# Four value-row buffers, first attention results in 256 rows, and grouped variances and spreading in the second output

## The edit

The value rows get four buffers in both projections. The first attention stores its result in 16 rows a head, with four stores in place of one, and its output product has two chunks; GpSimd adds the output's bias to x during the projection. In the second output the variances of each chunk go to 32 columns of the array of their own, and the spreading takes 32 rows of the array a chunk.

```diff
 class Projections:
-    def __init__(self, sc, mats, wv, vbias):
+    def __init__(self, sc, mats, wv, vbias, obias=None):
...
-            self.bias, self.vb = sc.sb("bias", [P, len(mats) * 2]), sc.sb("vb", [P, VC])
-            self.loads += [(self.bias[:], mats[0][1]), (self.vb[:], vbias.partition_broadcast(P))]
+            self.bias, self.vb, self.ob = sc.sb("bias", [P, len(mats) * 2]), sc.sb("vb", [P, VC]), sc.sb("ob", [P, H])
+            self.loads += [(self.bias[:], mats[0][1]), (self.vb[:], vbias.partition_broadcast(P)),
+                           (self.ob[:], obias.partition_broadcast(P))]
 def project_phase(...)
+    NV = 4
-        vs = sc.sb("vs", [P, 2, NHEAD, VW])
+        vs = sc.sb("vs", [P, NV, NHEAD, VW])
...
-                                 vs[:, t % 2].rearrange("p (g h) v -> p g (h v)", g=GV)).then_inc(s_vd[t % 2], 16)
+                                 vs[:, t % NV].rearrange("p (g h) v -> p g (h v)", g=GV)).then_inc(s_vd[t % NV], 16)
             @block.gpsimd
             def _(pool):
+                if vbias is not None:
+                    pool.wait_ge(s_w, 16 * nw)
+                    for n in range(NB):
+                        xb = x[:, n * TPB * H:(n + 1) * TPB * H].rearrange("p (t h) -> p t h", h=H)
+                        nc.gpsimd.tensor_tensor(xb, xb, pj.ob[:].unsqueeze(1).broadcast_to((P, TPB, H)), ALU.add)
...
-                    if t >= 2:
-                        dve.wait_ge(s_vd[u], 16 * (t // 2))
-                    src = psV[:, u, 0:VC].rearrange("p (h v) -> p h v", h=NHEAD)
+                    if t >= NV:
+                        dve.wait_ge(s_vd[u], 16 * (t // NV))
+                    src = psV[:, t % 2, 0:VC].rearrange("p (h v) -> p h v", h=NHEAD)
 attention_phase
-                        sp.dma_start(yT[ds(st * YR, YR), :], rec[:, s, :]).then_inc(s_yo[s], 16)
+                        for r in range(HV):
+                            sp.dma_start(yT[ds((st * HV + r) * DH, DH), :],
+                                         rec[r * VW:r * VW + DH, s, :]).then_inc(s_yo[s], 16)
 output_phase
-    NCH = NHEAD * VW // P
+    NCH = NHEAD * (VW if norm else DH) // P
...
-            sd = sc.sb("sd", [NHEAD, 2, BLK])
+            sd = sc.sb("sd", [P, 2, BLK])
-            psN = sc.ps("psN", [NHEAD, 2, BLK])
+            psN = sc.ps("psN", [P, 2, BLK])
...
-                        last = nc.tensor.matmul(psN[:, n % 2], C["hmean"][:, c * NHEAD:(c + 1) * NHEAD],
-                                                sq[:, n % 2, c, :], start=(c == 0), stop=(c == NCH - 1))
+                        last = nc.tensor.matmul(psN[c * VW:(c + 1) * VW, n % 2], C["hmean"],
+                                                sq[:, n % 2, c, :], start=True, stop=True)
...
-                            last = nc.tensor.matmul(psE[:, c, :], C["hspread"][0:NHEAD, c * P:(c + 1) * P],
-                                                    sd[:, n % 2], start=True, stop=True)
+                            own = slice(c * VW, (c + 1) * VW)
+                            last = nc.tensor.matmul(psE[:, c, :], C["hspread"][own, :],
+                                                    sd[own, n % 2], start=True, stop=True)
 lay_out
-    wo = np.zeros((NHEAD, VW, H), np.float32)
-    wo[:, :DH] = I["L0_attn_Wo"].T.reshape(NHEAD, DH, H)
-    wo[0, DH] = I["L0_attn_bo"]
-    D["L0_wo"] = by_chunk(wo.reshape(NHEAD * VW, H))
+    D["L0_wo"] = by_chunk(I["L0_attn_Wo"].T)
+    D["L0_bo"] = I["L0_attn_bo"]
```

More of the change, by code:

```diff
@@ L1101, in __init__, with project_phase @@
         if vbias is not None:
-            self.bias, self.vb = sc.sb("bias", [P, len(mats) * 2]), sc.sb("vb", [P, VC])
-            self.loads += [(self.bias[:], mats[0][1]), (self.vb[:], vbias.partition_broadcast(P))]
+            self.bias, self.vb, self.ob = sc.sb("bias", [P, len(mats) * 2]), sc.sb("vb", [P, VC]), sc.sb("ob", [P, H])
+            self.loads += [(self.bias[:], mats[0][1]), (self.vb[:], vbias.partition_broadcast(P)),
+                           (self.ob[:], obias.partition_broadcast(P))]
         self.loads += [(self.wv[:].rearrange("p (c v) -> p c v", c=HC), wv)]
-def project_phase(nc, name, D, xnT, pj, lv, vd, center, first_operands):
+def project_phase(nc, name, D, x, xnT, pj, lv, vd, center, first_operands):
     mats, vbias, VC, w, wv_sb, s_w = pj.mats, pj.vbias, pj.VC, pj.w, pj.wv, pj.s_w
@@ L1129, in project_phase @@
         s_out = [sc.sem(f"out{u}") for u in range(NL)]
-        s_vd = [sc.sem(f"vd{u}") for u in range(2)]
-        nw = nm + 1 + (2 if vbias is not None else 0)
+        s_vd = [sc.sem(f"vd{u}") for u in range(NV)]
+        nw = nm + 1 + (3 if vbias is not None else 0)
         units = [(m, half) for m in range(nm) for half in range(2)]
@@ L1159, in _ @@
                     sp.dma_start(vd[b * GV:(b + 1) * GV, :, kt * NHEAD // GV * VW:(kt + 1) * NHEAD // GV * VW].rearrange("g p c -> p g c"),
-                                 vs[:, t % 2].rearrange("p (g h) v -> p g (h v)", g=GV)).then_inc(s_vd[t % 2], 16)
+                                 vs[:, t % NV].rearrange("p (g h) v -> p g (h v)", g=GV)).then_inc(s_vd[t % NV], 16)
                 for u in range(NL):
                     sp.wait_ge(s_out[u], 16 * (NB * nu // NL))
-                for u in range(2):
-                    sp.wait_ge(s_vd[u], 16 * (NT // 2))
+                for u in range(NV):
+                    sp.wait_ge(s_vd[u], 16 * (NT // NV))
             @block.gpsimd
             def _(pool):
+                if vbias is not None:
[3 more added lines that the diff above has]
+                        nc.gpsimd.tensor_tensor(xb, xb, pj.ob[:].unsqueeze(1).broadcast_to((P, TPB, H)), ALU.add)
                 for u in range(NL):
@@ L1241, in _ @@
                 for t in range(NT):
-                    u = t % 2
+                    u = t % NV
                     dve.wait_ge(s_vm, t + 1)
-                    if t >= 2:
-                        dve.wait_ge(s_vd[u], 16 * (t // 2))
-                    src = psV[:, u, 0:VC].rearrange("p (h v) -> p h v", h=NHEAD)
+                    if t >= NV:
+                        dve.wait_ge(s_vd[u], 16 * (t // NV))
+                    src = psV[:, t % 2, 0:VC].rearrange("p (h v) -> p h v", h=NHEAD)
                     if center:
@@ L1497, in inverses_in @@
                     if not two and not (isinstance(use, int) and use == 0):
-                        sp.wait_ge(s_yo[s], 16 * use)
+                        sp.wait_ge(s_yo[s], 16 * HV * use)
                     sp.wait_ge(s_rd[s], 16 * (use + 1))
@@ L1533, in _ @@
                 for u in range(2):
-                    sp.wait_ge(s_yo[u], 16 * (steps * QB // 2 if two else steps // 2))
+                    sp.wait_ge(s_yo[u], 16 * (steps * QB // 2 if two else steps // 2 * HV))
             @block.gpsimd
@@ L1855, in body @@
                     after(act, s_ex, n, 2, n)
-                    nc.scalar.activation(sd[:, n % 2], psN[:, n % 2], ACT.Sqrt, bias=eps[0:NHEAD, 0:1]).then_inc(s_sd, 1)
+                    nc.scalar.activation(sd[:, n % 2], psN[:, n % 2], ACT.Sqrt, bias=eps[:, 0:1]).then_inc(s_sd, 1)
                 if norm:
@@ L1999 @@
 F32_CONSTS = (("ident", P), ("code", NT), ("dummy", 1), ("ecol1", E0), ("lower", NG0 * NG0), ("rev1", E1),
-              ("iota", P), ("hmean", NHEAD * VW // P * NHEAD), ("hspread", NHEAD * VW), ("merge", P // 2), ("lam_mul", 1),
+              ("iota", P), ("hmean", VW), ("hspread", P), ("merge", P // 2), ("lam_mul", 1),
               ("lam_add", 1))
@@ L2009, in constants @@
     t = np.arange(T)
-    head_of = (np.arange(NHEAD)[:, None] == np.arange(NHEAD * VW)[None, :] // VW).astype(float)
+    head_of = (np.arange(VW)[:, None] == p[None, :] // VW).astype(float)
     merge = np.zeros((P, P // 2))
@@ L2022, in constants @@
         rev1=row(E1 - np.arange(E1)), iota=row(p),
-        hmean=head_of.T.reshape(-1, P, NHEAD).transpose(1, 0, 2).reshape(P, -1) / VW,
-        hspread=np.concatenate([head_of, np.zeros((P - NHEAD, NHEAD * VW))]), merge=merge,
+        hmean=head_of.T / VW, hspread=np.tile(head_of, (P // VW, 1)), merge=merge,
         lam_mul=-second.astype(float)[:, None],
@@ L2149, in macaron_kernel @@
                 xnT = f.sb("xnT", [P, HC, T])
-                pj = Projections(f, [(D["L0_wq"], D["L0_bqk"], DH ** -0.5), (D["L0_wk"], None, 1.0)], D["L0_wv"], D["L0_bv"])
+                pj = Projections(f, [(D["L0_wq"], D["L0_bqk"], DH ** -0.5), (D["L0_wk"], None, 1.0)], D["L0_wv"], D["L0_bv"],
+                                 D["L0_bo"])
                 norm_phase(nc, "bn", x, stats, xnT, C["ident"], loads=pj.loads, s_w=pj.s_w)
-                project_phase(nc, "bp", D, xnT, pj, lv[0:2], vd0, False, first_operands(op))
+                project_phase(nc, "bp", D, x, xnT, pj, lv[0:2], vd0, False, first_operands(op))
             attention_phase(nc, "ba", D, C, op, vd0, yT, sums, None, 1, BIAS_MAX, s_m, 0, s_lk, (0, 0), s_first, 0)
@@ L2168, in macaron_kernel @@
```

(2 more changed lines are left out.)

## The program it belongs to

```python
# layer 0, 16 heads of 16
q = (x @ Wq.T + bq)...; k = (x @ Wk.T + bk)...; v = (x @ Wv.T + bv)...
weights = softmax(causal(q k / sqrt(16) + alibi))
y = weights @ v                       # 256 columns
return y @ Wo.T + bo                  # added to x
# layer 1, 16 heads, two maps each, values 32 wide
att = softmax(q1 k1) - lam_full * softmax(q2 k2)
y = att @ v                           # 512 columns
mu = mean(y); var = mean((y - mu)**2) # over the 32 columns of one head
y = (y - mu) / sqrt(var + 1e-5) * (1 - LAMBDA_INIT)
return y @ Wc                         # added to x
```

## The kernel as it stood

| What | Value |
| --- | --- |
| median of 3 runs | 5933.82 us (5912.31 to 5943.59) |
| span of the profiled execution | 5916.1 us (granted clock 0.916) |
| PE / DVE / ACT / POOL busy | 85% / 57% / 43% / 31% |
| first value rows `bp_vs`, evictions | 32 of 425 ns, 784.1 to 831.9 us; VectorE idle 29.2 us until a store had landed |
| second value rows `ep_vs`, evictions | 32 of 675 ns, 3266.2 to 3321.4 us; VectorE idle 34.3 us until a store had landed |
| first output `bo`, matmuls | 1771.1 to 1828.6 us |
| second output `eo`, variances to last product | 5154.5 to 5285 us |
| GpSimd, one 128x2048 f32 product `ba_rec` | 4523 ns |

### Profiler output for the unedited kernel

The page is one execution under the profiler, slowest core; times in us unless marked ns, Lnnn a source line. Parts: engine busy times, 40 slices in busy tenths (PEclk is TensorE's granted clock), DMA queues, the critical chain, the costliest instruction groups (busy, mean ns, idle before and its releaser), DMA issues. The chain is left out here.

```text
span 5916.1 us, 82750 instructions
## 1 busy us (share of the span) xinstructions
PE 5058.1 (85%) x29088; PEld 2711.9 (46%) x29088; DVE 3390.4 (57%) x6345; ACT 2567.7 (43%) x5102; POOL 1828.3 (31%) x1800
## 2 busy tenths in 40 slices
PE   6566489999978566499987999999999999799996
PEld 3455333333325455357973333333333333255896
DVE  7511468887846721241119788878888878343111
ACT  2311217776662311132215176766766766513221
POOL 2388311111101288534331122222222222104332
PEclk9778779999989687699998899999999999889998
DMA  3476561222213277606986411221221221120798
GB/s 107 116 148 149 138 171 33 62 58 68 62 53 104 76 156 151 149 26 212 330 269 198 108 37 40 63 49 40 64 47 40 64 48 40 55 69 1 267 318 268
DMA packets 503528, 659.28 MB, mean 111 GB/s; under 512 B 147310, under 2 KB 358318, under 8 KB 497998
## 3 DMA queue, kind: packets, MB, share of 16 engines
q1 hardware_dynamic: 370158, 500.99, 27.0%
q0 software_dynamic: 133056, 154.15, 13.2%
HBM read 489.33 MB, written 164.20 MB: 110 GB/s over the span
## 5 line engine op out<-in xcount | busy, mean ns | idle before, releaser
L1724 DVE TENSOR_REDUCE ea_mx<-ea_psA 128x1 f32<-128x512 f32 (+3 forms) x2304 | 1373.9, 653 | 242.0 <-PE ea_psA L1585 144.1
L1706 ACT ACTIVATE ea_pr<-ea_psB 128x512 f32<-128x512 f32 (+3 forms) x2560 | 1198.9, 535 | 567.4 <-PE ea_psB L1608 557.7
L1585 PE MATMUL ea_psA<-ex_kx,ex_qx 99*128 99x512 bf16 (+3 forms) x2560 | 868.4, 357 | 20.2 <-DVE ea_mx L1724 13.3
L1608 PE MATMUL ea_psB<-ex_qx,ex_kx 99*128 99x512 bf16 (+3 forms) x2560 | 846.2, 349 | 0.0
L1724 DVE TENSOR_REDUCE ba_mx<-ba_psA 128x1 f32<-128x512 f32 (+3 forms) x1152 | 686.2, 653 | 144.3 <-PE ba_psA L1585 95.6
L1706 ACT ACTIVATE ba_pr<-ba_psB 128x512 f32<-128x512 f32 (+3 forms) x1280 | 601.5, 536 | 288.9 <-PE ba_psB L1611 155.5
L1625 PE MATMUL ea_psO<-ea_pr,ea_vx 128*32 128x512 f32 (+3 forms) x5120 | 603.5, 543 | 20.9 <-POOL ea_pr L1554 14.0
L1585 PEld LDWEIGHTS ea_psA<-ex_kx,ex_qx 99*128 99x128 bf16 x2560 | 250.3, 98 | 551.8 <-DVE ea_mx L1724 427.8
L1585 PE MATMUL ba_psA<-bx_kx,bx_qx 108*128 108x512 bf16 (+3 forms) x1280 | 443.5, 364 | 7.8 <-PEq L1146 4.5
L1608 PE MATMUL ba_psB<-bx_qx,bx_kx 108*128 108x512 bf16 (+3 forms) x1280 | 424.9, 349 | 14.6 <-DMA bx_qx<-ba_mT 14.4
L1608 PEld LDWEIGHTS ea_psB<-ex_qx,ex_kx 99*128 99x128 bf16 x2560 | 246.5, 98 | 310.3 <-ACT ea_pr L1706 141.0
(11 more groups left out here) (528 smaller groups left out, 8260.9 us busy)
## 6 DMA issues: line engine op xcount, KB each, us to landing
de_wg<-in_L_rg SPq DMA_DIRECT2D x64, 512.0 KB, 4.7
de_wu<-in_L_ru SPq DMA_DIRECT2D x64, 512.0 KB, 5.9
de_wd<-in_L_rd SPq DMA_DIRECT2D x64, 512.0 KB, 7.3
fe_wg<-in_L_rg SPq DMA_DIRECT2D x64, 512.0 KB, 4.9
fe_wu<-in_L_ru SPq DMA_DIRECT2D x64, 512.0 KB, 5.9
fe_wd<-in_L_rd SPq DMA_DIRECT2D x64, 512.0 KB, 7.5
ae_w<-in_L_w SPq DMA_DIRECT2D x64, 384.0 KB, 3.6
ce_w<-in_L_w SPq DMA_DIRECT2D x64, 384.0 KB, 3.8
```

Source lines behind the costliest of these rows:

```text
L1585: last = nc.tensor.matmul(psA[:, slot, at:at + n], qx[0:KB, s, hh, t * P:(t + 1) * P], kx[0:KB, s, hh, k:k + n], start=True, stop=not diag)
L1608: last = nc.tensor.matmul(psB[:, slot, off:BLK], kx[0:KB, s, hh, kt * P:(kt + 1) * P], qx[0:KB, s, hh, Q * BLK + off:(Q + 1) * BLK], start ...
L1706: nc.scalar.activation(pr[:, j % 4, hh, off:BLK], psB[:, exp_slot(n), off:BLK], ACT.Exp).then_inc(s_exp, 1)
L1724: v.tensor_reduce(out, src, AX.X, ALU.max).then_inc(s_ar, 1)
```

## Timing with the edit

Run time went down by 1.1%.

The changed kernel takes 5859.11 us (median of 4 runs, 5851.84 to 5865.42), against 5929.81 us before with the run beside it added (5912.31 to 5943.59). The ratio is 0.9888, with a 95% interval of 0.9871 to 0.9905: 1.1% faster, 71 us by the medians.

A forecast was written before the change was run, and what follows sets the result against it. The prediction took TensorE to bound both outputs and the second value rows, and TensorE and DMA the first value rows once store waits went. Savings of 15 + 2 + 27 + 42 - 2 = 84 us took 5934 to 5850 us, range 5815 to 5895.

The forecast's parts named there:

- Second output: Second output: variances and spreading in groups of 32 fall from 64.6 to about 18 us on TensorE; 42 us saved.
- The allowance for VectorE: Second output: VectorE's 64.5 us depend on the product in turns, so 42 of the 46 us are counted.
- First output: First output: 256 rows instead of 512 halve the matmuls, TensorE's 57.8 us become 29, still above VectorE; 27 us saved.
- Value rows of the first attention: First attention's value rows: four buffers end VectorE's store wait, about 1.05 us a tile instead of 1.54; 15 us saved.
- the two bounds named: First attention's value rows: with the store wait gone, TensorE and the DMA bind at about 1.05 us a tile.
- Value rows of the second attention: Second attention's value rows: TensorE is already busy 52.5 of 59 us, so extra buffers save about 2 us.
- GpSimd's additions of the bias: Projection: GpSimd's additions run under it and only disturb VectorE a little, an estimated cost of 2 us.
- The result stores: First attention: four result stores in place of one are off the path; no cost was counted.
- The feared fall of the granted clock: Rival, outputs and stages behind: clock falls with TensorE less busy, groups don't overlap, gain eaten, 5945 us; no separate chance.

## Looking back

### Why the prediction was right, but for the additions' price

The forecast was 5850 us in a range of 5815 to 5895. Measured were 5859 us, 71 us less than before.

The main cause of the gain is TensorE's work in the two outputs: the second went from 130.5 to 91.5 us, the first from 57.8 to 30.8 us. TensorE was busy almost all of both stages before (127.9 of 130.5 us and 57.8 of 57.9), so most of what left its queue left the time.

- Second output, forecast 42 us for grouped variances and spreading. The stage gained 39.0 us in the profiles. The two kinds of matmul held TensorE 21.8 us in place of 64.6, where about 18 had been forecast. The allowance for VectorE, with which TensorE takes turns there, was 4 us and too small: TensorE's wait for the inverses alone grew from 1.1 to 9.1 us, and its idle time in the stage from 2.6 to 11.8. That the size came out all the same is in part luck, as the unchanged product took 58.7 us in place of 64.7. With variances and spreading put back alone the stage was 32.0 us longer than with the groups. The other 7 us of the 39 lie between two executions of the same instructions, with a granted clock of 0.89 in the one of the kernel before and 0.94 in that run. Its kernel took 5906 us, 47 us more than with the groups, but its profile was also 18.8 us longer in the second attention and up to the first variance, which that edit doesn't touch, so that total can't size the groups. Evidence ahead of the change existed only for groups of columns; groups of rows, the part at risk, overlap too: with the spreading alone over the whole array it took 3.70 us a block in place of 1.14, and the kernel 5873 us. That is a factor of 3.2 for four matmuls of 32 rows and 512 columns. The Trainium skill, page "TensorE: Matmul & The Clock Gate", section "Measured speedup vs the span model", gives 3.07 for this packing; the trace here agrees within 6%.
- First output, forecast 27 us for half the rows: 27.0 measured. With 512 rows put back, in a kernel without GpSimd's additions, its matmuls took 58.1 us again, against 29.5, and the kernel was 27 us slower.
- Value rows of the first attention, forecast 15 us for two more buffers: 17.2 measured, 0.99 us a tile in place of 1.54. The DMA engines were busy 95% of 797 to 831 us and TensorE 84% (28.56 of 34 us), so the two bounds named, TensorE and the DMA, were the right ones. The size was in part luck: the forecast of 1.05 us a tile lies below the 1.12 that TensorE's own 35.8 us make over 32 tiles, and the same records took TensorE 28.6 us after the change, at a granted clock of 0.95 in place of 0.89. With two buffers put back alone this stretch was 48.0 us, against 30.6, and the attention's start gave nothing back; the kernel's median was only 8 us longer, while the second attention, untouched by that edit, was 11.7 us shorter in its profile.
- Value rows of the second attention, forecast 2 us: 2.7 measured. VectorE's 34.3 us of waits for stores there were worth almost nothing, because TensorE was busy 52.5 of 59 us.
- GpSimd's additions of the bias, forecast to run under the projection and to "only disturb VectorE a little", 2 us: this step failed. The term had no row behind it. They cost 14.2 us in the projection, and without them, with the bias left out of the result, the kernel took 5845 us, 14 us less by the medians (8 less when each is set against the runs of the kernel before that were timed beside it). While the eight additions ran, 20.6 us long, VectorE's cast took 2.45 us in place of 0.43 and its subtraction 2.71 in place of 0.69: about the length of one addition (2.6 us). Seven operations of VectorE were lengthened so, by 13.7 us together. VectorE was busy 59.3 of 78 us in that stage before, with ScalarE and TensorE waiting for it in a ring of two buffers, so it made up for almost none of the loss. The Trainium skill, page "SBUF — State Buffer", section "Who interferes with whom", says that the two engines share one pair of ports, which an instruction of either holds for its whole length, and that a `tensor_tensor` of VectorE with two inputs in SBUF and a cast in a two-port mode contend for it. The trace agrees: these are the operations that stretched, while a memset beside the same additions kept its 0.485 us.
- The result stores, four in place of one, were called off the path. The first attention became 10.1 us longer. It was 842 and 847 us in the two kernels with one store a step and 848 to 854 us in the six with four, and TensorE's wait for the maxima's rows rose from 14.4 to 19.1 us with the change. Yet splitting the one store in four did not raise the kernel's time (5866 us, against 5872). Whether the stores cost anything is not settled.
- The feared fall of the granted clock came in part. Over the span it was 0.916 before and 0.915 after. In the first output it fell from 0.96 (1771.1 to 1829.0 us) to 0.90 (1776.0 to 1806.8 us), and in the projection from 1.00 to 0.74 (710 to 736 us), where TensorE was busy 16.7 us in place of 25.0 beside the additions. In the second output it did not fall (0.89 before, 0.91 after). The groups overlapped all the same, and the 5945 us of that rival were not reached.

The terms of the forecast sum to 84 us. The additions' mis-sized term takes 12 us from that, and 72 us would be left; 71 were measured. So close an agreement is in part luck: about 7 us of the second output's gain go with the clock of one execution, the first attention's 10.1 us stood in no term, and stages that nothing touched differed by more than that between executions.

### What to carry to other kernels

Read for each stage which engine is busy almost all of it, and count only what leaves that engine: the same four buffers were worth 17 us where stores were waited for with TensorE at 70%, and under 3 us where TensorE was at 89%, with nearly the same wait in the row. Work that is moved to GpSimd beside VectorE operations on SBUF is not free for want of a semaphore: here 20.6 us of GpSimd cost 14.2 us of the stage. Price it so where VectorE is busy; whether it is free where VectorE is idle was not measured. Small matmuls of 32 rows or 32 output columns belong in groups of their own when TensorE is the bound, which is a change of slices and constants; then count what the next engine takes back, here 8 us of waits for VectorE's inverses out of 43 us of TensorE's work.

### What the runs showed of the hardware that had not been expected

- Beside GpSimd's additions of about 2.6 us, VectorE's operations on SBUF took about as long as an addition: 0.43 to 0.69 us became 1.96 to 2.83 us, each starting right behind the one before it, while memsets kept their 0.485 us. This is as if the two engines took turns for whole instructions.
- Stores of value rows with four buffers kept the DMA engines 95% busy at 267 GB/s; with two buffers it was 62% at 177 GB/s for the same tiles.
- One matmul's records grew in groups (the spreading's mean from 646 to 764 ns), while the busy time of all of them fell from 32.3 to 11.0 us: the mean length of a record did not tell the cost of a group.
- A stage with the same instructions differed between the profiled executions of these kernels by up to 42 us (1715 to 1757 us in the second attention), which is over half of the whole gain.
